# Scoring two heads per step on TensorE: the exponent pairs and the maximum pairs of two heads issued together, ahead of the other products of both steps

## The chip, the cores and the metric

One core of a Trainium2 chip runs the whole kernel. The metric is the device time of one execution in microseconds (us); lower is better. Times given for a kernel are medians over several executions. Engines are named as in the profile: PE is TensorE (PEld its weight loads), DVE is VectorE, ACT is ScalarE, POOL is GpSimd, SP is the queue that issues most DMAs.

## What is computed

Sixteen batches, each a matrix of 128 features by 256 tokens. Attention with 8 heads of 16 dimensions, in which query, key and value are one projection, with a mask over keys and rows; then an output projection; then a feed-forward block with the signs of the weights; then the residual.

```python
xt = jnp.transpose(x, (0, 2, 1))
q = xt @ Wq.T
qh = q.reshape(B, T, NH, dk).transpose(0, 2, 1, 3)
scores = scale * jnp.einsum('bhqd,bhkd->bhqk', qh, qh)
logits = (scores * cmask + (1.0 - cmask) * NEG) * rmask
attn = jax.nn.softmax(logits, axis=-1)
ctx = jnp.einsum('bhqk,bhkd->bhqd', attn, qh)
out = ctx.transpose(0, 2, 1, 3).reshape(B, T, D) @ Wo.T
...
hidden = relu(jnp.einsum('bsd,hd->bsh', x, sign(up_weight)) * up_scale)
out = jnp.einsum('bsh,dh->bsd', hidden, sign(down_weight)) * down_scale * output_scale
x = x + out
```

## The kernel before

The program of each engine is a queue written out by hand; nothing reorders it, and the queues meet only at semaphores. The function `pipeline` gives all engines the same frame: a prologue (`first`), then slots, then an epilogue (`last`). A slot stands for one batch b and has eight steps, h = 0 to 7, one for each head. The slots of batches 3 to 14 come from a hardware loop of three turns, which begins and ends in the middle of an even slot. Batches 1 and 2 form the start-up, and batch 15 is the last slot.

**One step on TensorE** (`slot` in the block of `tensor`, L610). First `score_exp(b, r, h)` (L497): two bf16 products of 256 columns that write the scores of head h of batch b, keys down the partitions, into the bank `ps_exp[h % 2]`. The negated row maxima of that head are already among the contracted rows, so that ScalarE can take the exponential in one pass. Then `score_max(b1, r1, uses1, h)` (L486): two products that write the scores of head h of the next batch, queries down the partitions, into `ps_max[h % 2]`, for VectorE to reduce. Then the other products of the step:

- h = 1: `turn_maxima(b, 1)`, which transposes the maxima of heads 4 to 7 of batch b, and `attend(b - 1, ..., 1)`, probabilities times values for heads 4 to 7 of the batch before;
- h = 3: `project_v` for batch b + 2;
- h = 4: `attend(b, r, 0)`, which waits for the exponentials of heads 0 to 3, then `turn_maxima(b1, 0)`;
- h = 5: `project_q` for batch b + 3 and `project_out` of batch b - 1;
- the feed-forward block of a pair of batches, cut into four `up` units (eight fp32r products each) and eight `down` units (four each), spread over the steps by the tables `UP_AT` and `DOWN_AT`. An even slot has the `down` units of the pair before at h = 0, 2 and 3 and `up` unit 0 at h = 7. An odd slot has `up` units 1, 2 and 3 at h = 0, 2 and 3, one `down` unit at h = 6 and two at h = 7.

**The waits that bind the scores.** `ps_exp` and `ps_max` have two banks each. `score_exp` of head h waits until ScalarE has taken the exponential of head h - 2 out of the same bank (`exp_done`, L503). `score_max` of head h waits until VectorE has reduced head h - 2 (`maxed`, L490).

**ScalarE's queue** (L748) has in each step the exponential of head h first (`exps`, L731), and then its other work of the step: `values` (h = 3), `copy_maxima` (h = 1 and h = 4, L724), `q_high` and `o_high` (h = 5, L709 and L735), `q_middle` (h = 6), the conversion `hid_high` of an `up` unit (L746) one step after it, and `relu` (two activations, L741) in the step of the `up` unit. In an odd slot the queue around h = 4 is: exps 4, copy_maxima, hid_high of unit 3, exps 5, q_high, o_high, exps 6. The `relu` of unit 1 (h = 0) stands ahead of exps 1, that of unit 2 (h = 2) ahead of exps 3.

**VectorE's queue** (L949) has one `maximum` (L837) per step, and between them the context's normalisation, `o_low` (L881) and `split_projection` (L825, L829). `o_low` of batch b - 1 follows `o_high` and releases `up` unit 0 at h = 7 of an even slot (`o_lo_done`, L658).

**Start-up and end.** In the slots of batches 1 and 2, ScalarE also takes the signs of the feed-forward weights (L776, L781), one piece after each of exps 0 to 3, and waits for the weights' load ahead of them. There the maxima are added by two more products per head (`add_maxima`, L475). The last slot (batch 15) has no maximum scores, and its TensorE queue is followed by `attend(15, ..., 1)`, the rest of the `down` units and the feed-forward block of the last pair.

Of the kernel before, what the change touches and what calls it, by code (L numbers as in the profile page):

```python
# [72 lines left out]
def attention_ffn(nc, x, mask, wq_by_head, wq_by_dim, wq_padded, wo_t, up_t, down_t, up_scale, down_scale,  # L73
# [4 lines left out]
    with ctx:  # L78
# [349 lines left out]
        def _(pe):  # L428
# [6 lines left out]
            def project_v(b, i):  # L435

                if isinstance(b, int) and b < 2:
                    source = x_all[:, b, :]
                else:
                    pe.wait_ge(x_copied, b - 1)  # L440
                    source = x_copy[i]
                if not (isinstance(b, int) and b == 0):
                    pe.wait_ge(v_done, b)
                for t in range(TT):
                    mm = nc.tensor.matmul(ps_turn[:, t * D:(t + 1) * D], source[:, t * P:(t + 1) * P],  # L445
                                          wq_h[:, :], start=True, stop=True)
                mm.then_inc(v_projected, 1)
# [27 lines left out]
            def add_maxima(b, h, bank):  # L475

                pe.wait_ge(max_copied, b * 2 + (h // HALF + 1))
                maxima_rows = neg_max_rows[h // HALF][:, :].rearrange("s (a q) -> s a q", a=1)
                for t in range(TT):
                    mm = nc.tensor.matmul(bank[:, :].rearrange("p (k t q) -> p k t q", k=TT, t=TT)[:, :, t, :],  # L480
                                          picker[:, h % HALF * TT + t, :],
                                          maxima_rows.broadcast_to([P, TT, P]),
                                          start=False, stop=t == TT - 1)
                mm.then_inc(exp_scored, 1)

            def score_max(b, r, uses, h):  # L486

                if h == 0:
                    pe.wait_ge(stack_loaded[r], (uses + (r > 0)) * (16 * STACK_LOADS))
                pe.wait_ge(maxed, b * NH + (h - 1))  # L490
                for t in range(TT):
                    mm = nc.tensor.matmul(ps_max[h % 2][:, t * T:(t + 1) * T],  # L492
                                          stack[r][0:K_MASKED, QUERY, h, t * P:(t + 1) * P],
                                          stack[r][0:K_MASKED, KEY, h, :], start=True, stop=True)
                mm.then_inc(max_scored, 1)

            def score_exp(b, r, h):  # L497

                picked = isinstance(b, int) and (b == 1 or b == 2 and h < HALF)
                rows = K_MASKED if picked else K_ALL  # L500
                if h % HALF == 0 and not picked:
                    pe.wait_ge(max_loaded[h // HALF], b * 16 + (h // HALF - 2) * 16)
                pe.wait_ge(exp_done, b * NH + (h - 1))  # L503
                for t in range(TT):
                    mm = nc.tensor.matmul(ps_exp[h % 2][:, t * T:(t + 1) * T],  # L505
                                          stack[r][0:rows, KEY, h, t * P:(t + 1) * P],
                                          stack[r][0:rows, QUERY, h, :],
                                          start=t == 0 or not picked, stop=not picked)
                if picked:
                    add_maxima(b, h, ps_exp[h % 2])  # L510
                else:
                    mm.then_inc(exp_scored, 1)
# [97 lines left out]
            def slot(s, steps, before, ffn, ahead1, ahead):  # L610
                b, r, _ = s.batch(0)
                b1, r1, uses1 = s.batch(1)
                b2, r2, _ = s.batch(2)
                b3, r3, _ = s.batch(3)
                for h in steps:
                    score_exp(b, r, h)
                    if ahead1:
                        score_max(b1, r1, uses1, h)
                    if h == 3 and ahead1:

                        pe.wait_ge(max_copied, b * 2 + 2)
                        project_v(b2, r2 % 2)
                    if h == (1 if ahead1 else 0):

                        if not (isinstance(b, int) and b < 2):
                            pe.wait_ge(o_lo_done, b - 1)
                        turn_maxima(b, 1)
                    if h == 1 and before:
                        attend(b - 1, (r - 1) % RING, 1)
                    if h == 4:  # L630
                        if before:

                            pe.wait_ge(context_turned, b)
                        attend(b, r, 0)
                        if ahead1:

                            pe.wait_ge(v_done, b2 + 1)
                            turn_maxima(b1, 0)
                    if h == 5 and ahead:

                        pe.wait_ge(q_lo_done, b3 - 1)
                        if ffn and s.odd:
                            pe.wait_ge(relu_done, s.ffn(h)[0] * HT + HT)
                        project_q(b3, r3 % 2)
                    if h == 5 and before:
                        if isinstance(b, int) and b == 1:
                            pe.wait_ge(wo_loaded, 16)
                        if ahead1:

                            pe.wait_ge(max_copied, b * 2 + 3)  # L650
                        project_out(b - 1)
                    if ffn:
                        pair, i, k = s.ffn(h)
                        if k in UP_AT:
                            u = UP_AT[k]
                            if u == 0:

                                pe.wait_ge(o_lo_done, pair * 2 + 2)  # L658
                            if u == 1 and ahead:

                                pe.wait_ge(q_lo_done, b3 - 1)
                            if u >= 2:
                                pe.wait_ge(relu_done, pair * HT + 2 * u - 2)
                            up(i, u, up_bank[u])
                        for bi, u in DOWN_AT.get(k, ()):
                            if (bi, u) == (0, 0):

                                pe.wait_ge(relu_done, pair * HT + HT - 2)
                            if bi == 0:
                                pe.wait_ge(hid_lo_done, pair * HU + (u + 1))  # L670
                            down(bi, u, ps_down[:, bi * T:(bi + 1) * T])
                if isinstance(b, int) and b in (1, 2) and 0 in steps:

                    pe.wait_ge(signs_made, 4 * b)

            def last():
# [14 lines left out]
                for bi in range(2):  # L691
                    for u in range(HU):
# [4 lines left out]
                        down(bi, u, last_down[bi][:, 0:T])  # L697

            pipeline(pe, first, slot, last)


# [334 lines left out]
```

## Time and profile before

| | us |
|---|---|
| median of 3 runs | 223.57 (223.45 to 226.9) |
| profiled execution | 224.79 |
| its span, first to last instruction | 223.1 |

| engine | busy us | share of the span | instructions |
|---|---|---|---|
| PE | 200.0 | 90% | 1808 |
| PEld | 152.8 | 68% | 1808 |
| DVE | 158.3 | 71% | 342 |
| ACT | 140.1 | 63% | 326 |
| POOL | 73.4 | 33% | 90 |

The span is cut by the profile into 40 slices. PE is busy in nine tenths or more of nearly all slices from the 11th on, and the granted clock of TensorE shows 9 in all slices but some of the start-up. The costliest groups are the reductions L837 (84.5 us on DVE), the exponentials L731 (74.3 us on ACT) and, on PE, L505 (48.1), L492 (47.5), L528 (35.9) and the two forms of L554 (30.9 and 28.1). A PE row's duration includes the passage through the array, and neighbours overlap, so start-to-start distances tell the pace.

### The profile page before, as it was taken

The numbers are of one execution on the slowest core, as the hardware profiler recorded it, in microseconds if no ns is written. First come the engines' busy times: TensorE is split into PE (matmuls) and PEld (weight loads), VectorE is DVE, ScalarE is ACT, GpSimd is POOL, SyncE is SP. The second block draws the span as 40 slices with busy tenths as digits, with TensorE's granted clock in tenths as the row PEclk, the third lists the DMA queues.
The fourth block names the chain that finished last, engine by engine and source line by source line (L and its number), as shares of the span: only waits on it lengthen the run. The fifth ranks groups of instructions, "written<-read, shape, count | busy, mean of one in ns | idle before, by whom it ended". The sixth has DMA issues, their size and how long they took to land.

```text
span 223.1 us, 5700 instructions
## 1 busy us (share of the span) xinstructions
PE 200.0 (90%) x1808; PEld 152.8 (68%) x1808; DVE 158.3 (71%) x342; ACT 140.1 (63%) x326; POOL 73.4 (33%) x90
## 2 busy tenths in 40 slices
PE   0788869926999999999999999999999999999874
PEld 0555436614688878887888788878887888776764
DVE  5696675944477797779877977798779777941483
ACT  2125417717489478947894789478947894697150
POOL 1850110100144037404740474047404740344140
PEclk9999967995699999999999999999999999999999
DMA  5239998285635254525452546254525452010011
GB/s 162 76 88 275 245 267 218 89 232 174 162 86 143 86 143 134 145 85 146 130 143 83 143 130 143 83 143 130 143 84 143 130 143 83 1 51 0 0 50 47
DMA packets 27224, 27.66 MB, mean 124 GB/s; under 512 B 3238, under 2 KB 23370, under 8 KB 27210
## 3 DMA queue, kind: packets, MB, share of 16 engines
q1 hardware_dynamic: 26218, 25.38, 41.7%
q0 software_dynamic: 560, 1.84, 2.4%
q10 hardware_dynamic: 432, 0.26, 0.5%
q8 instruction: 8, 0.13, 0.3%
q14 instruction: 6, 0.05, 0.1%
HBM read 17.90 MB, written 9.46 MB: 123 GB/s over the span
## 4 chain that ended last, share of the span: by engine, by line
PE 76%; DMA 8%; DVE 5%; ACT 5%; SPq 3%; issue 1%; ACTq 0%
PE ps_exp L505 13%; PE ps_ctx L528 13%; PE ps_down L554 11%; PE ps_max L492 11%; PE ps_down L544 6%; PE ps_up L544 6%; PE ps_turn L536 3%; PE ps_turn L445 3%; PE ps_up L432 3%; DMA stack<-parts_dram 2%; DMA mask_first<-in_mask 2%; DMA down_raw<-in_down_t 2%; DMA parts_dram<-q_parts 2%; SPq L216 2%; ACT probs L731 1%
## 5 line engine op out<-in xcount | busy, mean ns | idle before, releaser
L837 DVE TENSOR_REDUCE maxima<-ps_max 128x2 f32<-128x512 f32 x126 | 84.5, 682 | 35.3 <-PE ps_max L492 34.0
L731 ACT ACTIVATE probs<-ps_exp 128x512 f32<-128x512 f32 x124 | 74.3, 603 | 27.1 <-PE ps_exp L505 23.0
L505 PE MATMUL ps_exp<-stack 99*128 99x256 bf16 (+1 forms) x240 | 48.1, 283 | 5.8 <-ACT probs L731 4.4
L492 PE MATMUL ps_max<-stack 97*128 97x256 bf16 x240 | 47.5, 282 | 2.0 <-DVE maxima L837 1.3
L386 POOL TENSOR_TENSOR hid_lo<-hidden,hid_hi 128x512 fp32r<-128x512 f32 x29 | 37.1, 1280 | 30.2 <-ACT hid_hi L746 29.7
L528 PE MATMUL ps_ctx<-probs,v_ones 128*32 128x256 f32 x512 | 35.9, 399 | 0.0
L554 PE MATMUL ps_down<-down_sign,hid_hi 128*128 128x256 f32 x112 | 30.9, 307 | 0.0
L505 PEld LDWEIGHTS ps_exp<-stack 99*128 99x128 bf16 (+1 forms) x240 | 16.3, 100 | 20.9 <-issue 11.7
L492 PEld LDWEIGHTS ps_max<-stack 97*128 97x128 bf16 x240 | 23.3, 100 | 7.8 <-DVE maxima L837 3.1
L393 POOL TENSOR_TENSOR out_all<-out_all,x_all (+1 forms) x7 | 8.9, 1272 | 58.8 <-DVE out_all L887 58.8
L554 PE MATMUL ps_down<-down_sign,hid_lo 128*128 128x256 f32 x112 | 28.1, 282 | 0.0
L339 POOL TENSOR_TENSOR x_masked<-x_all,mask_all 128x256 f32 (+1 forms) x14 | 9.4, 675 | 42.7 <-PE ps_up L432 29.8
L554 PEld LDWEIGHTS ps_down<-down_sign,hid_hi 128*128 128x128 f32 x112 | 21.2, 189 | 0.8 <-issue 0.4
L554 PEld LDWEIGHTS ps_down<-down_sign,hid_lo 128*128 128x128 f32 x112 | 21.3, 191 | 0.0
L528 PEld LDWEIGHTS ps_ctx<-probs,v_ones 128*32 128x32 f32 x512 | 14.1, 112 | 9.7 <-issue 4.5
L746 ACT CAST hid_hi<-hidden 128x512 fp32r<-128x512 f32 x28 | 17.5, 626 | 0.1
L544 PE MATMUL ps_up<-o_hi,up_sign 128*128 128x256 f32 x60 | 16.1, 302 | 0.0
L724 ACT COPY neg_max_rows<-ps_turn 16x128 bf16<-16x128 bf16 x32 | 7.9, 246 | 12.4 <-PE ps_turn L517 12.1
L544 PE MATMUL ps_down<-o_hi,up_sign 128*128 128x256 f32 x56 | 15.2, 305 | 0.3
L741 ACT ACTIVATE hidden<-ps_down,up_sc 128x256 f32<-128x256 f32 x28 | 11.7, 470 | 5.2 <-PE ps_down L544 5.2
L544 PE MATMUL ps_up<-o_lo,up_sign 128*128 128x256 f32 x60 | 14.9, 282 | 0.0
L861 DVE STREAM_TRANSPOSE turned_context<-ps_ctx 128x512 f32<-128x512 f32 x16 | 11.3, 708 | 4.6 <-PE ps_ctx L528 4.6
(115 smaller groups left out, 328.9 us busy)
## 6 DMA issues: line engine op xcount, KB each, us to landing
stack<-parts_dram SPq DMA_DIRECT2D x15, 384.0 KB
stack<-parts_dram SPq DMA_DIRECT2D x45, 128.0 KB
parts_dram<-q_parts SPq DMA_DIRECT2D x16, 192.0 KB, 2.1
parts_dram<-q_parts SPq DMA_DIRECT2D x16, 128.0 KB, 2.1
parts_dram<-q_parts SPq DMA_DIRECT2D x32, 64.0 KB, 1.7
out<-out_all POOLq DMA_DIRECT2D x7, 256.0 KB, 2.6
up_raw<-in_up_t SPq DMA_DIRECT2D x2, 512.0 KB, 6.6
down_raw<-in_down_t SPq DMA_DIRECT2D x2, 512.0 KB, 4.9
```

Source lines behind the costliest of these rows:

```text
L339: nc.gpsimd.tensor_tensor(x_masked[i][:, :], x_all[:, b, :], masks[:, b, :], ALU.mult).then_inc(x_masked_ready, 1)
L386: nc.gpsimd.tensor_tensor(hid_lo[:, 2 * u:2 * u + 2, :], hidden[:, 2 * u:2 * u + 2, :], hid_hi[:, 2 * u:2 * u + 2, :], ALU.subtract).then_ ...
L492: mm = nc.tensor.matmul(ps_max[h % 2][:, t * T:(t + 1) * T], stack[r][0:K_MASKED, QUERY, h, t * P:(t + 1) * P], stack[r][0:K_MASKED, KEY, ...
L505: mm = nc.tensor.matmul(ps_exp[h % 2][:, t * T:(t + 1) * T], stack[r][0:rows, KEY, h, t * P:(t + 1) * P], stack[r][0:rows, QUERY, h, :], s ...
L528: mm = nc.tensor.matmul(ps_ctx[32 * j:32 * j + 32, half * T:(half + 1) * T], v_ones[r][:, t, h, :], probs[:, h, t * T:(t + 1) * T], start= ...
L544: mm = nc.tensor.matmul(bank[:, t % 2 * 2 * D:(t % 2 + 1) * 2 * D], up_sign[:, k, t * P:(t + 1) * P], part[i][:, k, :, :].rearrange("p b s ...
L554: mm = nc.tensor.matmul(out_columns, part[:, t, bi * D:(bi + 1) * D], down_sign[:, t, :], start=t == 0 and part is hid_hi, stop=t == HT - ...
L731: nc.scalar.activation(probs[:, h, :], bank[:, :], ACT.Exp, scale=SCALE).then_inc(exp_done, 1)
L741: nc.scalar.activation(hidden[:, t, :], bank[:, t % 2 * 2 * D:(t % 2 + 1) * 2 * D], ACT.Relu, scale=up_sc[:, t:t + 1]).then_inc(relu_done, 1)
L746: nc.scalar.copy(hid_hi[:, 2 * u:2 * u + 2, :], hidden[:, 2 * u:2 * u + 2, :]).then_inc(hid_hi_done, 1)
L837: nc.vector.reduce_max(maxima[:, h // HALF, h % HALF, :], bank[:, :].rearrange("p (t k) -> p t k", t=TT), AX_X).then_inc(maxed, 1)
L861: nc.vector.transpose(turned_context[:, :], ps_ctx[:, :]).then_inc(context_turned, 1)
```

## The change

In TensorE's queue alone, and only within the slots: at even h the scores of heads h and h + 1 are issued together, first both exponent pairs, then both maximum pairs; at odd h no scores are issued. The other products of step h and then of step h + 1 follow, as they did. No product is added or removed, no wait is changed, the other engines' queues stay as they are, and `first` and `last` too.

```diff
                 for h in steps:
-                    score_exp(b, r, h)
-                    if ahead1:
-                        score_max(b1, r1, uses1, h)
+                    if h % 2 == 0:
+                        score_exp(b, r, h)
+                        score_exp(b, r, h + 1)
+                        if ahead1:
+                            score_max(b1, r1, uses1, h)
+                            score_max(b1, r1, uses1, h + 1)
                     if h == 3 and ahead1:
 
                         pe.wait_ge(max_copied, b * 2 + 2)
                         project_v(b2, r2 % 2)
```

## Rows read from the trace of the kernel before

**Rows 1.** By stretch, two slots: length, busy us of PE, PEld, DVE, ACT, POOL; granted clock.
```profile
102.96:125.22 22.26, 22.22 (x218) 17.82 (x218) 17.95 (x40) 16.96 (x40) 9.12 (x11) 1.00 0.47 134
```
**Rows 2.** Timeline of PE, end of an even slot, start of an odd (start, length).
```profile
127.14 0.38 PE L492 MATMUL ps_max<-stack 97*128 97x256 bf16 x2
127.57 0.39 PE L544 MATMUL ps_down<-o_hi,up_sign 128*128 128x256 f32 x1
...
128.63 0.39 PE L505 MATMUL ps_exp<-stack 99*128 99x256 bf16 x2
...
130.03 0.39 PE L505 MATMUL ps_exp<-stack 99*128 99x256 bf16 x2
130.26 0.38 PE L492 MATMUL ps_max<-stack 97*128 97x256 bf16 x2
130.58 0.22 PE L517 MATMUL ps_turn<-ident,neg_max 128*16 128x128 bf16 x1
...
131.59 0.39 PE L505 MATMUL ps_exp<-stack 99*128 99x256 bf16 x2
```
**Rows 3.** Timeline of PE, steps 4 and 5 of an odd slot.
```profile
114.02 0.22 PE L517 MATMUL ps_turn<-ident,neg_max 128*16 128x128 bf16 x1
114.18 0.39 PE L505 MATMUL ps_exp<-stack 99*128 99x256 bf16 x2
...
114.63 0.60 PE L432 MATMUL ps_up<-x_masked,wq_d 128*128 128x256 f32 x2
...
115.50 0.38 PE L505 MATMUL ps_exp<-stack 99*128 99x256 bf16 x2
```
**Rows 4.** Timeline of ACT, start of an odd slot: relus of units 0 and 1.
```profile
128.82 0.84 ACT L741 ACTIVATE hidden<-ps_down,up_sc 128x256 f32<-128x256 f32 x2 [0.50 <-PE ps_down L544]
...
130.54 0.86 ACT L741 ACTIVATE hidden<-ps_up,up_sc 128x256 f32<-128x256 f32 x2
131.26 0.62 ACT L731 ACTIVATE probs<-ps_exp 128x512 f32<-128x512 f32 x1
```
**Rows 5.** Timeline of ACT, steps 4 and 5 of an odd, then an even slot.
```profile
114.31 0.25 ACT L724 COPY neg_max_rows<-ps_turn 16x128 bf16<-16x128 bf16 x1
...
114.99 0.58 ACT L731 ACTIVATE probs<-ps_exp 128x512 f32<-128x512 f32 x1
115.48 0.34 ACT L709 CAST q_parts<-ps_up 128x256 bf16<-128x256 f32 x1
115.73 0.36 ACT L735 CAST o_hi<-ps_turn 128x256 fp32r<-128x256 f32 x1
...
125.29 0.25 ACT L724 COPY neg_max_rows<-ps_turn 16x128 bf16<-16x128 bf16 x1 [0.69 <-PE ps_turn L517]
125.58 0.60 ACT L731 ACTIVATE probs<-ps_exp 128x512 f32<-128x512 f32 x1
```
**Rows 6.** Timeline of DVE, steps 6 and 7 of an odd, then an even slot.
```profile
115.86 0.43 DVE L825 TENSOR_TENSOR ps_up<-ps_up,q_parts 128x256 f32<-128x256 f32 x1 [0.34 <-ACT q_parts L709]
116.20 0.41 DVE L881 TENSOR_TENSOR o_lo<-ps_turn,o_hi 128x256 fp32r<-128x256 f32 x1
...
127.09 0.42 DVE L881 TENSOR_TENSOR o_lo<-ps_turn,o_hi 128x256 fp32r<-128x256 f32 x1
...
128.36 0.68 DVE L837 TENSOR_REDUCE maxima<-ps_max 128x2 f32<-128x512 f32 x1
```
**Rows 7.** Chain that ended last, in order of time: a maximum pair early in batch 2.
```profile
51.63 0.43 PE ps_max L492 x2
```
**Rows 8.** Timeline of PE and ACT, the last slot (batch 15).
```profile
195.06 0.39 PE L505 MATMUL ps_exp<-stack 99*128 99x256 bf16 x2
...
199.62 0.84 ACT L741 ACTIVATE hidden<-ps_down,up_sc 128x256 f32<-128x256 f32 x2 [0.19 <-PE ps_down L544]
...
203.74 0.39 PE L505 MATMUL ps_exp<-stack 99*128 99x256 bf16 x2
...
205.01 1.07 PE L528 MATMUL ps_ctx<-probs,v_ones 128*32 128x256 f32 x16
```

## The prediction, made blind

> **What bounds the kernel now.** I read the page's busy shares first, in which TensorE leads; but a share is an average, so I went on to the busy time by stretch. Two slots of the steady part last 22.26 us and TensorE is busy 22.22 of them at the full granted clock [rows 1]. The chain that ended last runs there through TensorE alone. So in the steady part (about 60 to 190 us) every wait that TensorE takes is added to the time in full, and only work taken off TensorE or a cheaper order of the same work can shorten it. The timeline of TensorE shows one wait left per two slots, before `up` unit 0. The last maximum pair starts at 127.14, and with 0.22 us for it the unit could start at 127.36; it starts at 127.57, that is 0.21 late, 0.06 after `o_low` ends (127.09 + 0.42 = 127.51) [rows 2, 6]. From here I read the timelines of ScalarE and VectorE for one thing: how long before each score pair its bank came free.
>
> **What the order saves.** Nothing is added or removed, so the direct saving can only lie in changes between kinds of products. An exponent pair and a maximum pair together take 0.45 us (114.18 to 114.63) [rows 3]. From the exponent pair at 128.63 to the one at 130.03 there are 1.40 us [rows 2]: 0.45 for the two pairs and 0.95 for eight fp32r products, 0.119 each. A step from fp32r products to scores therefore costs about 0.01 us, and four such steps a batch are saved: 0.05 us a slot. The steps into and out of `attend` are dearer. Turn and 16 products take 131.59 - 130.03 - 0.45 = 1.11 us [rows 2], and of that 0.10 is the entry: the turn starts 0.32 after the maximum pair (130.26 to 130.58) where 0.22 is the pair's own time. The change gives `attend` other neighbours at h = 1 (`up` or `down` products ahead of it in place of a maximum pair) and at h = 4 (`project_q` behind it), but not fewer entries and exits. That could be worth from 0 to 0.10 us at each (the entry's excess), and as well cost as much; I take 0, since the narrow products still stand between wide ones on both sides.
> The Trainium skill, "TensorEngine Tiling (Array Packing)", section Key Properties, says that "Changing tiling mode (not just tile) drains the TensorE". The dearer entry in rows 2 agrees with it, and by that rule the number of such entries, and so the price, stays the same: the sum would be the one below. Were the price to fall by 0.1 at both places in 13 slots, it would be up to 2.6 us less.
>
> **What the order costs: cover.** An exponent pair of an odd head needs the exponential of head h - 2. Before, the whole of step h - 1 (its scores and its other products) lay between the start of step h - 1 and that pair; now it stands 0.23 us behind the pair of head h - 1. ScalarE's queue is unchanged and puts other work ahead of the odd exponentials. Three places follow.
>
> *Head 3 in an odd slot.* Count from the first exponent pair of the slot, S. Four score pairs take 0.90 and `up` unit 1 0.95, so the unit is issued by S + 1.84 (1.85 less the saved 0.01). The relu of a unit starts 0.19 after that point: 128.82 against 128.63 [rows 2, 4]. Relu 1 starts at S + 2.03, exps 1 stands 0.72 behind it (130.54 to 131.26) and lasts 0.62 [rows 4], and the pair is released 0.06 later: S + 3.43. TensorE itself comes from S + 1.84 through turn and `attend` (1.11) to the pair of head 2 at S + 2.95 and to that of head 3 at S + 3.18. It waits 0.25 us. Queued behind it are the maximum pairs of heads 2 and 3, `up` 2, `project_v` and `up` 3.
>
> *Head 7 in an odd slot.* Count from the turn at h = 4, t. The copy of the maxima starts at t + 0.29 (114.02, 114.31), exps 5 0.68 later, behind the hid_high of unit 3, and lasts 0.58 [rows 3, 5]. So the bank of head 7 is free at t + 0.29 + 0.68 + 0.58 + 0.06 = t + 1.61. TensorE now needs only 0.16 for the turn (114.02 to 114.18) [rows 3], 0.87 for `project_q` and `project_out` (114.63 to 115.50) [rows 3] and 0.22 for head 6: t + 1.25. It waits 0.36 us. Before, both pairs of head 5, the maximum pair of head 6 and a `down` unit lay between as well: 0.45 + 0.22 + 4 x 0.119 = 1.15 us more.
> The two waits less 0.05 give +0.56 us for an odd slot, and there are six with all steps (batches 3 to 13): **+3.4 us**.
>
> *`up` unit 0 in an even slot.* Here no hid_high stands before exps 5, which starts 0.29 after the copy [rows 5], at t + 0.58. The bank of head 7 is free at t + 0.58 + 0.60 + 0.06 = t + 1.24, just in time. q_high starts 0.49 after exps 5, VectorE's split 0.38 after that, `o_low` 0.34 later and lasts 0.42 [rows 5, 6], release 0.06: t + 2.27. TensorE is at the unit at t + 1.25 + 3 x 0.22 = t + 1.91. It waits 0.36 where it waited 0.21; with the 0.02 left of the saving, +0.13 us in five full even slots: **+0.65 us**.
>
> *VectorE.* The maximum pair of head 1 needs head 7's reduction of the slot before. It stands 1.27 after `o_low` starts and lasts 0.68 (127.09, 128.36) [rows 6]; in an even slot that is t + 1.85 + 1.27 + 0.68 + 0.06 = t + 3.86. The pair is reached at t + 2.27 + 1.06 (127.57 to 128.63) [rows 2] + 0.67 = t + 4.00. So it costs nothing, with 0.14 to spare. Were that cover gone, each 0.1 would cost 0.1 in each even slot.
>
> *Start-up.* Early in batch 2, ScalarE waits for the `down` weights' load, with exps 1 queued behind the sign. TensorE used to issue the maximum pair of head 2 ahead of the wait for exps 1; now that pair stands behind head 3's exponent pair, at the lower granted clock, where it takes 0.43 [rows 7], and `project_v`, the values, the last sign and head 4 follow. Against it, head 1 of batch 1 can now run while the stack for batch 2 is still loading, which lets q_middle and with it the weights' load come perhaps 0.1 earlier. I take **+0.3 us**, between -0.3 and +0.9.
>
> *The last slot.* In the last even slot the pairs of head 5 go ahead of the turn, and `project_out` waits for the copy behind that turn, so the slot of batch 15 starts 0.44 late (two pairs), at 195.06 + 0.44 = 195.50 [rows 8]. Head 3 again waits for exps 1, at S + 3.44 = 198.94. `up` 2 is issued by + 0.22 + 0.95 = 200.11, its relu starts at 200.30 against 199.62, 0.68 late [rows 8]. ScalarE is without a gap from there to exps 5, so head 7 moves from 203.74 to 204.42. Behind it now stand three `down` units, 12 x 0.119 = 1.43, where two stood; with 0.23 for the pair and 0.10 to enter, `attend` starts at 206.18 against 205.01 [rows 8]: **+1.2 us**, and the rest of the end hangs on it.
>
> **Sum.** 3.4 + 0.65 + 0.3 + 1.2 = 5.5 us. The profiled execution took 224.79 (span 223.1 and 1.7 around it), 1.2 above the median of 223.57. On its own time the sum is 230.3; on the median 229.1. I say **229.0**, 2.4% slower.
>
> **The rivals.** A measurement of this kernel tells about 2% (4.5 us) from no change, so slower begins near 228.0 and faster below 219.1.
> *The waits are mostly covered (not slower).* If head 7's bank in the odd slot comes free by t + 1.25 and head 3's by S + 3.2, the odd slots cost nothing, and 0.65 + 0.3 and the end's later start of 0.44 remain: about 225. For it: each wait is only 0.25 to 0.36 us, and the release of 0.06 and relu's start come from a single pattern. Against it: the two terms of ScalarE are sums of measured distances that repeat in every slot. The point that decides is whether the two waits together are under 0.4 us a slot pair. Chance 0.26.
> *The neighbours are cheaper (faster or no change).* If `attend` loses 0.1 at each changed side, up to 2.6 us come back; but in the odd slots what comes ahead of head 3 only lengthens its wait, since exps 1 sets it, so about 2 remain. With the waits: 227. Only without waits would it be 221 to 222. Chance 0.08, of which 0.02 for faster than 219.1.
> *VectorE becomes the bound.* If the 0.14 of room is used up, the maximum pairs of heads 1 and 7 wait for reductions; 0.3 us in each of 12 slots is 3.6 more: about 232.5. For it: VectorE's work now meets two pairs at once. Against: the margin holds by the rows. Chance 0.06.
> *The clock.* A granted clock at its lower level doubles product times, as the 0.43 for a pair in rows 7 against 0.22 shows. Four more microseconds that way would give about 233. Rows 1 show 1.00 over a stretch with the 0.21 wait in it. Chance 0.02. The Trainium skill, "TensorE: Matmul & The Clock Gate", section A second HAM failure mode, tells of a kernel whose frequent small idles between product groups made the clock oscillate; by that rule the new waits could do it, and the trace so far does not agree.
>
> **How the numbers follow.** The forecast case has 0.58, with a range of its own from 227.0 to 231.0: the start-up's bounds (-0.6, +0.6), the end (-0.7) and the waits (0.05 either way, 17 times). The whole range is 225.5 to 231.3: below lies most of the covered case's lower half, above the last two rivals. For slower (over 228.0) I count 0.49 of the forecast's 0.58, 0.03 of the first rival and 0.08 of the last two: 0.60. Faster 0.02; the rest, 0.38, is within 2%.
>
> **What would show it.** In the after trace: a wait before the exponent pair of head 7 (and 3) in odd slots put down to ACT probs, 0.36 and 0.25 us, with six of each; a pair of slots of 22.95 in place of 22.26; exps 5 to start as before 0.97 after the turn. If the idle before L505 adds up to under 1.5 us in the steady part, the cover was longer than I read. If L492 waits for L837, VectorE is the bound. If the pair of slots is shorter than 22.26, the neighbours were cheaper.

## The result and the profile after

The changed kernel takes 229.09 us (median of 4 executions, 228.28 to 230.88) against 224.18 for the kernel before, measured again with it. The ratio is 1.0241 with a 95% interval from 1.015 to 1.0332: slower, most likely by a little more than 2%, though the interval reaches below that. Ratios go by means and leave out executions in a slower state, here one of the kernel before (226.9), so this one stands for 5.4 us where the medians differ by 4.9. The forecast was 229.0, with 0.60 on slower by over 2%.

The page of the profile after: its span, its busy times, the granted clock, the engines on the chain of work that ended last, and the two groups of score products on PE:

```profile
span 226.8 us, 5700 instructions
PE 202.3 (89%) x1808; PEld 151.4 (67%) x1808; DVE 156.7 (69%) x342; ACT 138.5 (61%) x326; POOL 73.3 (32%) x90
PEclk9999967995999999999999999999999999999999
...
PE 56%; ACT 18%; issue 9%; DMA 7%; DVE 5%; SPq 3%; ACTq 1%
...
L505 PE MATMUL ps_exp<-stack 99*128 99x256 bf16 (+1 forms) x240 | 41.4, 282 | 7.1 <-ACT probs L734 4.6
L492 PE MATMUL ps_max<-stack 97*128 97x256 bf16 x240 | 38.5, 280 | 2.0 <-DVE maxima L840 1.6
...
L505 PEld LDWEIGHTS ps_exp<-stack 99*128 99x128 bf16 (+1 forms) x240 | 18.6, 99 | 21.8 <-ACT probs L734 10.6
```

The number of instructions is the same, and no slice after the start-up has a lower clock. On the chain that ended last, ScalarE now has 18% of the span; in the kernel before the same line is

```profile
PE 76%; DMA 8%; DVE 5%; ACT 5%; SPq 3%; issue 1%; ACTq 0%
```

The other clue is in the last line of the page: before the weight loads of the exponent pairs, the largest cause of idle time is now the exponential on ScalarE (10.6 us; it was 5.8 before). The line numbers of the other engines have moved by three: L734 is what was L731.

Busy time by stretch, for two pairs of slots, each from the first exponent pair of an odd slot to that of the next odd slot; the counterpart is [rows 1]:

```profile
106.61:129.47 22.86, 22.66 (x219) 17.79 (x217) 17.66 (x40) 16.71 (x40) 9.11 (x11) 1.00 0.44 122
129.47:152.35 22.88, 22.65 (x218) 17.77 (x216) 17.39 (x40) 16.80 (x40) 9.12 (x11) 1.00 0.46 122
```

The pair of slots lasts 22.87 us where it lasted 22.26, at the full granted clock both times: 0.61 us more. PE counts as busy for 22.66 of it, 0.44 more than before with the same products, because the row of one product still runs while the next one waits. The busy share would have hidden most of the loss.

Timeline of the changed kernel, PE and ACT, around head 3 and head 7 of an odd slot; the counterparts are [rows 3] to [rows 5]:

```profile
109.37 0.60 ACT L734 ACTIVATE probs<-ps_exp 128x512 f32<-128x512 f32 x1
109.55 0.11 PEld L505 LDWEIGHTS ps_exp<-stack 99*128 99x128 bf16 x2 [0.41 <-issue]
109.55 0.86 PE L505 MATMUL ps_exp<-stack 99*128 99x256 bf16 x4
...
110.02 0.11 PEld L505 LDWEIGHTS ps_exp<-stack 99*128 99x128 bf16 x2 [0.36 <-ACT probs L734]
...
114.91 0.22 PE L517 MATMUL ps_turn<-ident,neg_max 128*16 128x128 bf16 x1
115.06 0.30 PEld L432 LDWEIGHTS ps_up<-x_masked,wq_d 128*128 128x128 f32 x2 [0.27 <-issue]
115.06 0.70 PE L432 MATMUL ps_up<-x_masked,wq_d 128*128 128x256 f32 x2
115.19 0.25 ACT L727 COPY neg_max_rows<-ps_turn 16x128 bf16<-16x128 bf16 x1
115.35 0.61 ACT L749 CAST hid_hi<-hidden 128x512 fp32r<-128x512 f32 x1
115.59 0.62 PE L536 MATMUL ps_turn<-wo,context 128*128 128x128 f32 x4
115.87 0.58 ACT L734 ACTIVATE probs<-ps_exp 128x512 f32<-128x512 f32 x1
116.05 0.85 PE L505 MATMUL ps_exp<-stack 99*128 99x256 bf16 x4
116.51 0.11 PEld L505 LDWEIGHTS ps_exp<-stack 99*128 99x128 bf16 x2 [0.36 <-ACT probs L734]
```

Exps 5 starts 0.96 after the turn (114.91 to 115.87) and ends at 116.45; the weights of head 7 start to load 0.06 after that. Exps 1 ends at 109.97, and head 3's weights load from 110.02. A row of four exponent products lasts 0.61 where nothing holds it up; here it lasts 0.86 and 0.85. So the waits are 0.25 and 0.24. Over the odd slots of the steady part TensorE's start-to-start distances give 0.25 before head 3, and before head 7 0.25 and 0.28 in turn (0.27 in the mean). The third thing to see is the load of `project_q`'s weights: it starts at 115.06, 0.15 after the turn, with `project_q` itself, and `project_q` takes 0.53 until `project_out` (115.06 to 115.59). In the kernel before the same load overlapped the maximum pair of head 5, and the step took 0.43:

```profile
114.52 0.30 PEld L432 LDWEIGHTS ps_up<-x_masked,wq_d 128*128 128x128 f32 x2
```

In the even slot, `up` unit 0 still waits for `o_low`, and by no more than before: the maximum pairs start at 127.77, so by the prediction's way of counting the unit could start at 127.77 + 0.44 = 128.21, and it starts at 128.41. That is 0.20 late, but the wait costs more than it shows: from a maximum pair through a free unit to the next exponent pair there are 1.17 us (130.03 - 128.63 - 0.23 in [rows 2]), and through unit 0 there are 1.49 (127.14 to 128.63), 0.32 more. After the change it is 0.31 more (129.47 - 127.77 - 0.22 for the other maximum pair - 1.17).

```profile
127.77 0.60 PE L492 MATMUL ps_max<-stack 97*128 97x256 bf16 x4
127.93 0.42 DVE L884 TENSOR_TENSOR o_lo<-ps_turn,o_hi 128x256 fp32r<-128x256 f32 x1
128.41 0.38 PE L544 MATMUL ps_down<-o_hi,up_sign 128*128 128x256 f32 x1
```

**Where the time went.** The starts of `up` unit 0 in the even slots cut the profile into start-up, steady part and end. Before, they stand at 60.79, 83.05, 105.31, 127.57, 149.83, 172.09 and 194.01; after, at 59.59, 82.46, 105.55, 128.41, 151.29, 174.16 and 197.05.

| stretch | before | after | difference |
|---|---|---|---|
| start to the first unit 0 (batch 2) | 60.79 | 59.59 | -1.20 |
| five pairs of slots (batches 2 to 12) | 111.30 | 114.57 | +3.27 |
| last pair, to unit 0 of batch 14 | 21.92 | 22.89 | +0.97 |
| from there to attend of batch 15's second half | 11.00 | 11.74 | +0.74 |
| from there to the end | 18.09 | 18.01 | -0.08 |
| span | 223.10 | 226.80 | +3.70 |

One of the five pairs took 23.09, with a wait of 0.48 before head 7, as the conversion on ScalarE ahead of exps 5 began 0.21 later than elsewhere; the other four took 22.86 to 22.88. The -1.20 of the start-up can't be put down to the change: 0.6 of it is there when the first input lands (at 5.53 against 6.10 in the chain). At head 4 of batch 2 only 0.35 is left (53.86 against 54.21). The other 0.85 comes after that, where the granted clock is back at its full level sooner (1.00 from 58 to 59 us, where the kernel before has 0.50); whether the new order has a part in that is not shown. Without the start-up the profiles differ by 4.9 us, which is also the difference of the medians.

### The profile page after: what moved, and what is told of

Read it like the earlier page. It is cut to its first block, busy times and chain, and to the rows that moved or that the text cites. A ratio compares the mean times of both kernels' runs of the same rounds, so it can differ in the third digit from the quotient of the medians.

```text
span 226.8 us, 5700 instructions
## 1 busy us (share of the span) xinstructions
PE 202.3 (89%) x1808; PEld 151.4 (67%) x1808; DVE 156.7 (69%) x342; ACT 138.5 (61%) x326; POOL 73.3 (32%) x90
## 4 chain that ended last, share of the span: by engine, by line
PE 56%; ACT 18%; issue 9%; DMA 7%; DVE 5%; SPq 3%; ACTq 1%
PE ps_down L554 11%; PE ps_exp L505 10%; PE ps_max L492 9%; PE ps_ctx L528 7%; ACT hidden L744 7%; PE ps_down L544 7%; ACT probs L734 6%; ACT hid_hi L749 3%; DMA stack<-parts_dram 2%; PE ps_turn L536 2%; PE ps_up L432 2%; PE ps_turn L445 2%; DMA mask_first<-in_mask 2%; DMA down_raw<-in_down_t 2%; DMA parts_dram<-q_parts 2%
## 5 line engine op out<-in xcount | busy, mean ns | idle before, releaser
L840 DVE TENSOR_REDUCE maxima<-ps_max 128x2 f32<-128x512 f32 x126 | 82.4, 678 | 31.9 <-PE ps_max L492 31.1
L734 ACT ACTIVATE probs<-ps_exp 128x512 f32<-128x512 f32 x124 | 72.7, 600 | 17.3 <-PE ps_exp L505 14.4
L505 PE MATMUL ps_exp<-stack 99*128 99x256 bf16 (+1 forms) x240 | 41.4, 282 | 7.1 <-ACT probs L734 4.6
L492 PE MATMUL ps_max<-stack 97*128 97x256 bf16 x240 | 38.5, 280 | 2.0 <-DVE maxima L840 1.6
L505 PEld LDWEIGHTS ps_exp<-stack 99*128 99x128 bf16 (+1 forms) x240 | 18.6, 99 | 21.8 <-ACT probs L734 10.6
L554 PE MATMUL ps_down<-down_sign,hid_hi 128*128 128x256 f32 x112 | 30.1, 302 | 0.0
L828 DVE TENSOR_TENSOR ps_up<-ps_up,q_parts 128x256 f32<-128x256 f32 x13 | 5.6, 433 | 13.2 <-ACT q_parts L712 13.1
```

The lines of the kernel that those rows point to most:

```text
L492: mm = nc.tensor.matmul(ps_max[h % 2][:, t * T:(t + 1) * T], stack[r][0:K_MASKED, QUERY, h, t * P:(t + 1) * P], stack[r][0:K_MASKED, KEY, ...
L505: mm = nc.tensor.matmul(ps_exp[h % 2][:, t * T:(t + 1) * T], stack[r][0:rows, KEY, h, t * P:(t + 1) * P], stack[r][0:rows, QUERY, h, :], s ...
L554: mm = nc.tensor.matmul(out_columns, part[:, t, bi * D:(bi + 1) * D], down_sign[:, t, :], start=t == 0 and part is hid_hi, stop=t == HT - ...
L734: nc.scalar.activation(probs[:, h, :], bank[:, :], ACT.Exp, scale=SCALE).then_inc(exp_done, 1)
L840: nc.vector.reduce_max(maxima[:, h // HALF, h % HALF, :], bank[:, :].rearrange("p (t k) -> p t k", t=TT), AX_X).then_inc(maxed, 1)
```

## The experiments

My theory: the cost is lost cover. The exponent pair of an odd head now follows directly on that of the even head, so the exponential of head h - 2, which ScalarE's queue holds behind relus, copies and conversions, is on the path. The rival: grouping itself is dearer on TensorE. A second rival: VectorE can't take two maximum pairs at once. The executions of one kernel spread over 1 to 5 us, so the argument goes by the distances in the profiles, which in the steady part repeat to some hundredths of a us; the medians only have to agree.

**1. The same order on ScalarE too** (e1_act_paired).

```diff
                 for h in steps:
-                    exps(b, h, ps_exp[h % 2])
+                    if h % 2 == 0:
+                        exps(b, h, ps_exp[h % 2])
+                        if h < 6:
+                            exps(b, h + 1, ps_exp[(h + 1) % 2])
+                    if h == 7:
+                        exps(b, h, ps_exp[h % 2])
```

> TensorE's queue as in the changed kernel; on ScalarE, within each slot, the exponentials of heads 1, 3 and 5 are moved directly behind those of heads 0, 2 and 4, ahead of the conversion, relu and copy that stood between. My theory (the cost is ScalarE's other work that stands ahead of the odd exponentials): the two waits of an odd slot, 0.25 us before head 3 and 0.25 to 0.36 before head 7, vanish, the odd slot goes from 12.0 us back to about 11.45 and a pair of slots from 22.86 to about 22.3; the last slot gets back 0.7; in all 4 us less than the changed kernel, about the kernel before plus 0.5. Rival (the new order itself costs, by TensorE's changes between kinds of products): the pair of slots stays at 22.8 and the time within 0.5 us of the changed kernel.

Measured: 224.93 against 224.71, ratio 1.0011 (0.9979 to 1.0043), the time of the kernel before. Busy time by stretch, and the PE rows of one odd slot:

```profile
127.89:150.24 22.35, 22.31 (x219) 17.99 (x217) 17.45 (x40) 16.86 (x40) 9.13 (x11) 1.00 0.46 125
```
```profile
108.48 0.61 PE L505 MATMUL ps_exp<-stack 99*128 99x256 bf16 x4
...
113.73 0.70 PE L432 MATMUL ps_up<-x_masked,wq_d 128*128 128x256 f32 x2
114.27 0.62 PE L536 MATMUL ps_turn<-wo,context 128*128 128x128 f32 x4
114.72 0.60 PE L505 MATMUL ps_exp<-stack 99*128 99x256 bf16 x4
```

TensorE's order is that of the changed kernel, to the instruction, and both waits are gone: the rows of four last 0.61 and 0.60. The end gets its 0.74 back too (from unit 0 of batch 14 to the last attend: 204.85 - 193.88 = 10.97). What stays of the pair of slots, 22.35 against 22.26, is 0.54 for `project_q` in place of 0.43, twice, less what the order saves between kinds of products, 0.13 by difference. The rival on TensorE falls: it explains 0.09 of 0.61.

**2. Only heads 0, 1 and 4, 5 together** (e2_pair_0_4).

```diff
-                    if h % 2 == 0:
+                    if h in (0, 4):
                         ... (both heads' pairs, as in the changed kernel)
+                    elif h - 1 not in (0, 4):
+                        score_exp(b, r, h)
+                        if ahead1:
+                            score_max(b1, r1, uses1, h)
```

> Only heads 0, 1 and heads 4, 5 are scored together; heads 2, 3, 6 and 7 stand in their own steps as before. My theory: heads 3 and 7 keep their cover, so no wait on ScalarE in odd slots, odd slot about 11.45, even slot 10.86, pair 22.3; in all about 1 us above the kernel before. Rival (each grouped pair costs by itself): half of the changed kernel's loss in a pair of slots, 22.56.

Measured: 226.52, ratio 1.010 (1.0065 to 1.0136), so above the 1 us I had written. Unit 0 starts at 105.80 and 128.26: a pair of slots of 22.46, between the two forecasts. The rows show no wait on ScalarE, as I had said; the 0.20 above the kernel before is `project_q` again, which still follows the turn directly in both slots (0.54 in the odd one, by start-to-start distance), and 0.08 before the maximum pair of head 1 in the even slot, whose weights wait for VectorE, less what the order saves. The five pairs together take 1.3 us more than before (one of them 22.71), the last pair 0.6 (22.50 against 21.92) and the end 0.3 less: 1.6 by the profiles, 1.8 by the medians. Timeline of PE, steps 5 to 7 of the odd slot, with the pairs of heads 6 and 7 apart:

```profile
137.54 0.70 PE L432 MATMUL ps_up<-x_masked,wq_d 128*128 128x256 f32 x2
...
138.53 0.38 PE L505 MATMUL ps_exp<-stack 99*128 99x256 bf16 x2
...
139.46 0.39 PE L505 MATMUL ps_exp<-stack 99*128 99x256 bf16 x2
```

**3. Only the exponent pairs together** (e3_exponents_only).

```diff
                     if h % 2 == 0:
                         score_exp(b, r, h)
                         score_exp(b, r, h + 1)
-                        if ahead1:
-                            score_max(b1, r1, uses1, h)
-                            score_max(b1, r1, uses1, h + 1)
+                    if ahead1:
+                        score_max(b1, r1, uses1, h)
```

> Only the exponent pairs of two heads are issued together; each maximum pair stands in its own step as before. My theory: one maximum pair (0.22 us) now lies between up unit 1's end and head 3 and between the turn and head 7, and the relu of unit 1 starts 0.22 earlier, so the wait before head 3 shrinks from 0.25 to about 0.03 and that before head 7 from 0.24 to about 0.1; odd slot 11.6, pair of slots 22.45; the last slot as in the changed kernel, since it has no maximum pairs; in all about 2 us above the kernel before. If grouping as such costs, the loss is like the changed kernel's, 22.8 for a pair of slots.

Measured: 227.52, ratio 1.0112 (1.0064 to 1.016), pair of slots 22.52 (105.97 to 128.49). The waits shrink, but less than I wrote: the rows of four last 0.73 and 0.77, that is 0.12 and 0.16 over 0.61 (timeline of PE, heads 2 and 3, then heads 6 and 7 of an odd slot).

```profile
132.52 0.73 PE L505 MATMUL ps_exp<-stack 99*128 99x256 bf16 x4
...
138.81 0.77 PE L505 MATMUL ps_exp<-stack 99*128 99x256 bf16 x4
```

The other odd slots have 0.12 to 0.16 too, but for one of 0.36 before head 7. I had let relu 1 start 0.22 earlier with unit 1; but ScalarE's queue holds exps 0 and a conversion ahead of it, as before the change. It starts 1.90 after the slot's first pair (131.46 - 129.56), 0.13 sooner than in the changed kernel, and the wait is 0.13 shorter. The total is 2.8 us above the kernel before by the medians, where I had said 2; behind the start-up the profile too is 2.8 longer. Here a maximum pair stands between the turn and `project_q`, and the latter takes 0.43 again. That shows what the 0.10 is: not the grouping, but wide fp32 products whose weights come directly behind the narrow ones. Run 7 has the same 0.54 with `project_q` directly behind `attend`.

**4. Only the maximum pairs together** (e4_maxima_only).

```diff
-                    if h % 2 == 0:
-                        score_exp(b, r, h)
-                        score_exp(b, r, h + 1)
-                        if ahead1:
-                            score_max(b1, r1, uses1, h)
-                            score_max(b1, r1, uses1, h + 1)
+                    score_exp(b, r, h)
+                    if ahead1 and h % 2 == 0:
+                        score_max(b1, r1, uses1, h)
+                        score_max(b1, r1, uses1, h + 1)
```

> Only the maximum pairs of two heads are issued together; each exponent pair stands in its own step as before. My theory: no wait on ScalarE, since every exponent pair keeps its cover. VectorE: the maximum pair of head 1 comes 0.95 us or more earlier than before and meets the reduction of head 7, for about 0.2 us in each odd slot; pair of slots 22.3 to 22.5, in all 0 to 1.5 us above the kernel before. If VectorE had been the cause of the loss, this one would lose as much as the changed kernel, 4 us or more.

Measured: 226.8, ratio 1.0125 (1.0077 to 1.0174), pair of slots 22.43 to 22.48 (105.58, 128.01, 150.49). The total is 2.1 us above by the medians and 2.8 by the ratio, beyond the 1.5 I had allowed; the profile is 1.5 longer behind the start-up. What the rest is stays open: six executions spread over 3.4 us. In TensorE's start-to-start distances there is no wait on ScalarE, and one on VectorE of the size forecast, but in the other slot: the maximum pair of head 1 of the even slot waits for head 7's reduction, and the row of four lasts 0.79 in place of 0.60 (timeline of PE).

```profile
140.79 0.79 PE L492 MATMUL ps_max<-stack 97*128 97x256 bf16 x4
```

In the changed kernel the two exponent pairs ahead of the maximum pairs give VectorE that time, and in the steady part no such row is longer than 0.60. So VectorE is not the cause of the loss, though it would be the next to bind.

**5 and 6. Only the end, only the start** (e5_end_only, e6_start_only): scored in pairs only where `isinstance(b, int) and b >= 14`, or `b <= 2` (within the hardware loop b is no `int`).

> Heads are scored in pairs only in the last two slots (second half of batch 14, batch 15); all else as in the kernel before. My forecast put 1.2 us on the end: head 5's pairs ahead of the turn start the last slot 0.44 late, head 3's wait for exps 1 delays up 2 and its relu, and head 7's pair then stands ahead of three down units. Expected: pair of slots in the steady part 22.26, attend of batch 15's second half 1.0 to 1.2 us later against the steady part than in the kernel before, total 1 us more. Rival (the end is bound by the chain through VectorE and relus that follow, and hides it): under 0.3 us.

> Heads are scored in pairs only in the slots of batches 1 and 2 (first half); all else as in the kernel before. My forecast put 0.3 us on the start-up, between -0.3 and 0.9. Expected: from the landing of the stack for batch 2 to the exponent pair of head 4 of batch 2 about 0.25 us more than the kernel before (21.7), the steady part 22.26 per pair of slots, total within 0.5 us of the kernel before. Rival (the grouping in the start-up changes when the granted clock rises and so moves a microsecond): total 1 us or more off in one direction.

Measured for the end: 225.55, ratio 1.0051 (1.0013 to 1.0089), about 1.1 us. The steady pairs take 22.25 and 22.26, and the timeline of PE has the end of the changed kernel:

```profile
196.94 0.39 PE L544 MATMUL ps_down<-o_hi,up_sign 128*128 128x256 f32 x1
...
208.69 1.07 PE L528 MATMUL ps_ctx<-probs,v_ones 128*32 128x256 f32 x16
```

The last pair lasts 22.36 against 21.92 (+0.44), and from unit 0 to the attend there are 11.75 us against 11.00 (+0.75): 1.19 in all, and nothing behind it hides it. The profiled execution is the longest of the twelve (228.47), but 2.5 us of that lie ahead of unit 0 of batch 2 (63.30 against 60.79).

Measured for the start: 224.64, ratio 1.0026 (0.9992 to 1.006). That agrees with 0.3 us and can't confirm it; the interval excludes a microsecond less, but not a microsecond more (1.3). Steady pairs 22.25 to 22.27. From the landing of the stack for batch 2 to head 4 of batch 2 the chain has 21.69 us before (32.52 to 54.21) and 21.93 in the changed kernel (31.93 to 53.86), a difference of the size forecast, in one profile each. How far the order moves the clock's rise in the start-up stays open: the start of unit 0 in batch 2 ranges from 58.59 to 63.30 over the profiles of the other runs, with and without grouping.

**7. The turn ahead of attend, in the changed kernel** (e7_turn_first).

```diff
                     if h == 4:
+                        if ahead1:
+                            pe.wait_ge(v_done, b2 + 1)
+                            turn_maxima(b1, 0)
                         ... (wait for context_turned)
                         attend(b, r, 0)
-                        if ahead1:
-                            pe.wait_ge(v_done, b2 + 1)
-                            turn_maxima(b1, 0)
```

> The changed kernel with one more edit on TensorE: at h = 4 turn_maxima of the next batch goes ahead of attend. The copy of the maxima, and with it the conversion and exps 5 on ScalarE, come 0.9 us earlier. My theory (head 7 waits for exps 5 behind the copy and the conversion): the wait of 0.27 before head 7 in odd slots vanishes, that of 0.25 before head 3 stays; the pair of slots goes from 22.87 to about 22.6. The 0.10 us that project_q loses behind the narrow products stays, since it still follows them. If grouping as such makes TensorE slower, the pair stays at 22.87.

Measured: 228.67, ratio 1.0206 (1.0161 to 1.0251); every pair of slots of the steady part 22.64 or 22.65. Timeline of PE, head 3, the turn, `project_q` and head 7 of one odd slot:

```profile
134.40 0.86 PE L505 MATMUL ps_exp<-stack 99*128 99x256 bf16 x4
...
138.87 0.22 PE L517 MATMUL ps_turn<-ident,neg_max 128*16 128x128 bf16 x1
...
139.88 0.70 PE L432 MATMUL ps_up<-x_masked,wq_d 128*128 128x256 f32 x2
...
140.86 0.70 PE L505 MATMUL ps_exp<-stack 99*128 99x256 bf16 x4
```

Head 3 keeps its 0.25, head 7's wait falls to 0.10. This confirms the chain copy, conversion, exps 5 as what head 7 waits for: the only thing changed is how early it begins. The wait doesn't vanish, as I had said it would, because the copy is no longer held by the turn but by ScalarE's queue: it starts 1.00 after the turn (139.87), behind relu 3 and exps 4, and exps 5 comes only 0.19 sooner after head 4's scores than in the changed kernel (2.64 for 2.83). The last pair takes 22.21, as head 5's pairs no longer stand ahead of the turn there; the end keeps its length (209.64 - 197.90 = 11.74). Behind the start-up the profile is 2.0 us shorter than that of the changed kernel; the medians differ by 0.4. They come from 4 executions each, measured apart, and the start-up of the profiled one was long (unit 0 at 62.46), so the total neither confirms nor refutes it.

**8 and 9. Towards a better kernel** (e8_out_first, e9_out_and_turn_first). Both start from the kernel before. In run 8 `project_out` stands ahead of `project_q`, with `o_high` and `o_low` moved likewise:

```diff
-                    if h == 5 and ahead: ... project_q(b3, r3 % 2)
                     if h == 5 and before: ... project_out(b - 1)
+                    if h == 5 and ahead: ... project_q(b3, r3 % 2)
```

> The kernel before, with project_out ahead of project_q at h = 5, o_high ahead of q_high on ScalarE and o_low ahead of the split of q on VectorE. TensorE's one wait of the steady part, 0.21 us before up unit 0, hangs on the chain project_out, o_high, o_low; this order gives it 0.43 us of cover. Expected: pair of slots 22.05 in place of 22.26, in all 1.3 us less than the kernel before (ratio 0.994). Rival (the wait is only exchanged for one on VectorE or on head 7's maxima): pair 22.26, ratio 1.

Measured: 223.94, ratio 0.9973 (0.9933 to 1.0012), so the total alone shows no change; pair of slots 22.16, not 22.05. The wait before unit 0 is gone, which gives back the 0.31 that it cost in fact and not the 0.21 that I had counted; but `project_out`, now first, takes 0.54 in both slots, 0.10 more each (timeline of PE, 136.85 to 137.39):

```profile
136.85 0.70 PE L536 MATMUL ps_turn<-wo,context 128*128 128x128 f32 x4
137.39 0.60 PE L432 MATMUL ps_up<-x_masked,wq_d 128*128 128x256 f32 x2
```

Run 9 adds the swap of run 7:

> The kernel before with the three swaps of e8_out_first, and at h = 4 turn_maxima of the next batch ahead of attend. In e8 project_out took 0.54 us where it took 0.44 before; my reading is that it is released by the copy of the maxima 0.1 late, so its weight load starts late. With the turn ahead of attend the copy comes 0.9 earlier. Expected: project_out back at 0.43 to 0.44, pair of slots 22.05 against 22.16 and 22.26, total 1.3 to 1.8 us under the kernel before (ratio 0.993). Rival (the 0.1 is the price of that product behind a maximum pair, not a wait): pair stays at 22.16.

Timeline of PE, the same place in run 9:

```profile
135.84 0.61 PE L536 MATMUL ps_turn<-wo,context 128*128 128x128 f32 x4
136.29 0.60 PE L432 MATMUL ps_up<-x_masked,wq_d 128*128 128x256 f32 x2
```

Measured: 222.29 against 224.32, ratio 0.9944 (0.9911 to 0.9977), pairs of slots 21.92 and 22.05. `project_out` is back at 0.45, so the 0.1 had been the late release by the copy. The shorter pairs have 0.34 less than the 22.26 before: the wait before unit 0 was worth more than its visible 0.21. Where a pair takes 22.05, `attend` at h = 4 of the even slot starts 0.12 after the turn (145.35, 145.47) and not 0.01; what it waits for there stays open. This version beats both kernels, by 0.6% the one before.

**10. Grouping with its known costs removed** (e10_grouped_with_cover): run 9, with heads 0 and 1, 2 and 3, 6 and 7 scored together on TensorE and exps 1 and 3 moved as in run 1.

> e9 with the heads 0 and 1, 2 and 3, 6 and 7 scored together, but 4 and 5 apart (so that a score pair stands between the turn or attend and the projections), and with the exponentials of heads 1 and 3 moved directly behind those of 0 and 2 on ScalarE. Every known cost of the change is taken away and its saving of the steps between kinds of products kept. Expected: no wait on ScalarE, pair of slots 21.95 to 22.05, total 1.3 to 2 us under the kernel before. Rival (VectorE: the maximum pair of head 1 meets head 7's reduction, as the 0.19 in e4): pair 22.1 to 22.3.

Measured: 222.66, ratio 0.997 (0.993 to 1.0009); pairs of slots 21.9 to 22.2. The waits before heads 3 and 7 are gone; head 1's exponent pair in the odd slot waits 0.02 to 0.05 for exps 7, and its maximum pair meets VectorE (a wait of 0.17 by the start-to-start distances, 0.53 from the maximum pairs to unit 1 where 0.36 is free of waits). Timeline of PE:

```profile
104.20 0.77 PE L492 MATMUL ps_max<-stack 97*128 97x256 bf16 x4
104.73 0.36 PE L544 MATMUL ps_up<-o_hi,up_sign 128*128 128x256 f32 x1
```

So even with its cover restored the grouping shows no gain over run 9: what it saves between kinds of products it gives back to VectorE. The two totals can't be told apart (222.66 and 222.29); behind the start-up its profile is 1.0 us longer.

## Why the prediction was right, and where a step missed

The size came out right (229.0 forecast, 229.09 measured), and the mechanism was shown by taking it away (runs 1, 7) and by parts (2, 3, 5). That the two agree to 0.1 is luck: the executions of the changed kernel spread over 2.6 us. Not every term was right, and two errors offset each other.

| term | forecast | measured in the profiles |
|---|---|---|
| wait before head 3, odd slot | 0.25 | 0.25 |
| wait before head 7, odd slot | 0.36 | 0.25 to 0.28 |
| `project_q` directly behind the turn | 0 | 0.10, each slot |
| wait before `up` unit 0, even slot | 0.36 | 0.20, as before the change |
| odd slot | +0.56 | +0.54 (106.61 to 118.61, against 106.37 to 117.83) |
| even slot | +0.13 | +0.06 (118.61 to 129.47, against 117.83 to 128.63) |
| pair of slots | 22.95 | 22.87 |
| maxima, VectorE | no wait | no wait |
| start of the last slot and its attend | +0.44, +1.2 in all | +0.44, +1.19 (run 5) |
| start-up | +0.3 | ratio 1.0026, uncertain (run 6) |

- **Head 3**: right to 0.02 in each distance; relu, exps 1 and the release 0.05 after it stand as added up.
- **Head 7**: the release was right (exps 5 ends 1.54 after the turn; I had 1.55). TensorE came later than I had it, since `project_q` takes 0.10 longer. So the wait is 0.27 and the slot's length nearly the same: the 0.10 went from the wait to the product.
- **"I take 0"** for the new neighbours of `attend` is the step that failed. On the side of h = 1 nothing changed (the turn starts 0.10 late behind the unit, as it did behind the maximum pair). On the side of h = 4 the narrow products are now followed by fp32 weights, two loads in 0.30 us [0.27 <-issue], where two bf16 loads took 0.11, and the load is not hidden. My bound of 0 to 0.10 "and as well cost as much" held the value.
- **The price of the exit.** I had taken the price as fixed by the number of changes between narrow and wide products, which stays the same. The runs show that it depends on what comes next. The weight load behind the turn starts 0.15 after the turn's start (114.91, 115.06), 0.07 before its row ends; between wide products a load starts with the product before it. The rule of the Trainium skill, "TensorEngine Tiling (Array Packing)", Key Properties, that a change of tiling mode drains TensorE, agrees with these rows in that the load comes late; the rows don't name the mode.
- **`up` unit 0**: I had forecast that the wait grows from 0.21 to 0.36, and it stays 0.20. Most of that is again the 0.10 of `project_q`: TensorE comes to the unit 2.02 after the turn (126.19 to 128.21), where I had 1.91. The rest is `o_low`, released 2.22 after the turn, where I had 2.27. There I had exps 5 start 0.29 after the copy, from [rows 5]; that distance was the wait for its scores. They are now there, and it starts 0.16 after the copy, but the steps behind it took 0.02 to 0.04 longer each. So the even slot costs 0.06: the 0.10 less what the order saves. The sum also took the wait at what it shows, 0.21; runs 8 and 9 show that such a wait costs about 0.1 more.
- **VectorE**: my sum for the margin counted the release of 0.06 twice. `o_low` starts at t + 1.79 by its own terms, not t + 1.85, so the margin was 0.20 and not 0.14. The profile has 0.20 (head 7's reduction ends at 129.88, the maximum pair of head 1 starts at 130.14), though the pair's weights start to load 0.11 ahead of it. Run 4 took the margin away and got the wait. The clock stayed at its full level through the steady part.
- **A sign that would have misled**: I had written that the idle time before L505 would be over 1.5 us in the steady part. On the rows of the products it is 1.2 (60 to 190 us), since the row before a wait runs on into it; on the weight loads it is 11.3, of which 4.6 end with ScalarE. The load rows, or start-to-start distances, show a wait in full.

The forecast of 229.0 rests on 223.57 + 5.5; the kernel before was then measured at 224.18 to 224.71, so the difference is the better comparison: 4.9 by the medians and by the profiles behind the start-up, 5.4 by the ratio. Of the 0.6 between 5.5 and the profiles' 4.9, 0.3 is the start-up, which they leave out, and 0.2 the five pairs of slots (3.27 for 5 x 0.69 = 3.45).

## What to carry to other kernels

When work is regrouped on the engine that bounds, count for each moved instruction the time between the release of its buffer and its new place, with the other engine's queue as it stands; two banks cover two steps only while the consumer's queue puts nothing long ahead of its part. Grouping on one engine wants the same grouping in the queue of the engine that empties the banks: here that one edit gave back 0.52 of 0.61 us a pair of slots. And look at the waits that the timeline of the bounding engine still shows before regrouping anything: swaps of order that took away one wait, seen as 0.2 us and worth 0.3 (runs 8 and 9), brought more than the grouping did in any form tried.

## What the hardware showed that I had not expected

- Behind narrow products (stationary 128 x 16 or 128 x 32) the next weight load does not start during the product before it, as it does elsewhere, but 0.15 after the turn's start (115.06 behind 114.91) and 0.31 after that of the last product of `attend` (109.55 behind 109.24). With the bf16 weights of an exponent pair (two loads in 0.11 us) the step behind the turn costs about 0.10 us less than with the fp32 weights of `project_q` (two loads in 0.30 us). In the middle of wide products the same fp32 load is hidden (114.52, with `project_q` at 114.63).
- A product released by a semaphore just in time still loses about 0.1 us, as its weights are loaded only after the release (run 8: load at 136.84, product at 136.85, 0.54 for `project_out`; run 9, with an early release: load at 135.74, product at 135.84, 0.45). `up` unit 0, released 0.2 late, lost 0.3.
- Where nothing else held them, ScalarE and VectorE repeated their distances between instructions to some hundredths of a us from slot to slot and from kernel to kernel (turn to the end of exps 5: 1.55 before, 1.54 after), which is why sums of them held so well; the start-up, with its transfers and the clock's rise, varied by more than a microsecond.
